# Multi-query attention with block turns on VectorE, and MLP rows normalised ahead

**Profiler page.** One profiled execution on the slowest core, in us unless ns is written; L12 is line 12 of the kernel. 1 busy time (PEld: TensorE's weight loads), 2 busy tenths in 40 slices (PEclk: granted clock), 3 DMA queues, 4 the chain that ended last, 5 costly groups with the idle time before them and its releaser, 6 DMA issues. The chain is left out here.

```text
span 1296.9 us, 22885 instructions
## 1 busy us (share of the span) xinstructions
PE 976.8 (75%) x7513; PEld 646.2 (50%) x7513; DVE 689.2 (53%) x2406; ACT 627.8 (48%) x1485; POOL 513.3 (40%) x421
## 2 busy tenths in 40 slices
PE   3788624388998867466899999995549078885997
PEld 2334302266666645244566666774549045553654
DVE  1666586378778547332344444453501258885443
ACT  1666445277777623111678877782038034441110
POOL 2010028566566400000344444452242539996111
PEclk8899955599999969788799999999569579997999
DMA  4000000000000041701000000000021100001000
GB/s 99 1 1 0 1 1 1 8 2 2 2 0 1 2 134 36 215 1 52 1 9 10 10 8 8 9 2 1 8 80 37 47 1 2 1 1 44 4 17 17
DMA packets 39327, 28.33 MB, mean 22 GB/s; under 512 B 8497, under 2 KB 35010, under 8 KB 39234
## 3 DMA queue, kind: packets, MB, share of 16 engines
q1 hardware_dynamic: 38210, 25.06, 7.0%
q0 software_dynamic: 1024, 2.10, 0.6%
HBM read 22.04 MB, written 5.11 MB: 21 GB/s over the span
## 5 line engine op out<-in xcount | busy, mean ns | idle before, releaser
L1075 POOL TENSOR_TENSOR l2a_probs<-l2a_probs,l2a_inverse 128x1024 f32<-128x1024 f32 x64 | 121.1, 1893 | 140.8 <-DVE l2a_inverse L1311 140.8
L1329 DVE CUSTOM_DVE_ANT_0 l2a_masked<-l2a_scores,l2a_mask 128x256 f32<-128x256 f32 x256 | 93.3, 421 | 133.0 <-PE l2a_scores L1184 127.2
L1271 ACT ACTIVATE l2a_probs<-l2a_masked,l2a_minus_max 128x256 f32<-128x256 f32 x256 | 126.2, 497 | 4.4 <-DVE l2a_minus_max L1329 4.3
L2839 POOL TENSOR_TENSOR l1a_probs<-l1a_probs,l1a_minus_max 128x512 f32<-128x512 f32 x96 | 97.6, 1040 | 62.5 <-DVE l1a_minus_max L3128 62.5
L3128 DVE CUSTOM_DVE_ANT_0 l1a_probs<-l1a_scores,l1a_mask 128x256 f32<-128x256 f32 x256 | 91.9, 420 | 15.7 <-PE l1a_scores L2914 11.3
L1261 ACT ACTIVATE l2a_probsT<-l2a_turned 128x1024 f32<-128x1024 f32 x64 | 65.6, 1024 | 56.3 <-PE l2a_turned L1149 54.0
L559 ACT ACTIVATE l0a_probs<-l0a_scores 128x1024 f32<-128x1024 f32 x64 | 62.3, 1021 | 32.6 <-PE l0a_scores L470 32.6
L2067 POOL TENSOR_TENSOR l3a_probs<-l3a_probs,l3a_inverse 128x1024 f32<-128x1024 f32 x32 | 75.5, 2360 | 0.0
L1184 PE MATMUL l2a_scores<-l2a_kT,l2a_qT 64*128 64x256 f32 x512 | 74.5, 410 | 0.6 <-ACT l2a_values L1242 0.6
L1161 PE MATMUL l2a_out_sums<-l2a_probsT,l2a_values 128*64 128x256 f32 x512 | 69.4, 392 | 4.0 <-ACT l2a_probsT L1261 3.3
L3043 ACT ACTIVATE l1a_probsT<-l1a_turned 128x512 f32<-128x512 f32 x96 | 54.2, 601 | 33.5 <-PE l1a_turned L2932 33.2
(11 more groups left out here) (358 smaller groups left out, 2180.0 us busy)
## 6 DMA issues: line engine op xcount, KB each, us to landing
route_w<-in_L_ffn_w SPq DMA_DIRECT2D x1, 2048.0 KB, 13.3
route_w<-in_L_ffn_w SPq DMA_DIRECT2D x4, 512.0 KB, 9.1
l2a_mask<-in_mask_BxSxS_ff SPq DMA_DIRECT2D x8, 256.0 KB, 2.8
route_slots_in<-route_zeros SPq DMA_DIRECT2D x1, 1472.0 KB, 7.1
route_slots_out<-l2r_y SPq DMA_DIRECT2D x23, 64.0 KB, 1.5
l1f_w_gate<-in_L_ffn_w SPq DMA_DIRECT2D x1, 1408.0 KB, 6.6
l1f_w_up<-in_L_ffn_w SPq DMA_DIRECT2D x1, 1408.0 KB, 10.6
l2r_rows<-route_slots_in SPq DMA_DIRECT2D x5, 256.0 KB, 4.9
```

Of the source, the lines that this page charges most:

```text
L1075: pool.tensor_tensor(buf, buf, inverse[:, u % 4, :].unsqueeze(2).to_broadcast([P, G, S]), ALU.mult).then_inc(scaled, 1)
L1271: last = act.activation(probs[:, u % 4, j, :], masked[:, u % 2, j, :], ACT.Exp, scale=-1.0, bias=minus_max[:, u % 2, j:j + 1], accum_out=s ...
L1329: last = dve.tensor_tensor_reduce(out=masked[:, u % 2, j, :], in0=scores[u % 2][:, j, :], in1=mask[:, par, u // 4, :], scale=-1.0, scalar= ...
L2839: pool.tensor_tensor(rows, rows, minus_max[:, r % 2, 2 * s:2 * s + 2].unsqueeze(2).to_broadcast([P, 2, S]), ALU.subtract).then_inc(lowered, 1)
```

**Starting point.**

- time, median of 3 runs: 1297.38 us (1292.6 to 1301.27)
- the profiled execution: 1298.68 us, its span 1296.9 us, mean granted clock 0.872
- PE, DVE, ACT, POOL busy: 75%, 53%, 48%, 40% of the span
- l2f_up products: from 524.6 to 598.9 us
- l2a_masked (first and last start): 625.5 and 882.0 us

**Computes.**

```python
scale = DIM_HEAD ** (-0.5)                    # 16 heads of width 64, b = 8, n = j = 256
xn = layer_norm(x, ln_g, ln_b)
cn = layer_norm(context, cln_g, cln_b)
q = (xn @ Wq).reshape(b, n, HEADS, DIM_HEAD).transpose(0, 2, 1, 3) * scale
k, v = jnp.split(cn @ Wkv, 2, axis=-1)
sim = jnp.einsum('bhid,bjd->bhij', q, k) + mask[:, None, :, :]
attn = jax.nn.softmax(sim, axis=-1)
out = jnp.einsum('bhij,bjd->bhid', attn, v)
out = out.transpose(0, 2, 1, 3).reshape(b, n, INNER) @ Wout
val, gate = jnp.split(xn @ W1, 2, axis=-1)
out = out + jax.nn.silu(gate) * val @ W2      # added to x
```

**Modification.** The common function for attention with its switch is replaced by one that serves this layer alone. VectorE turns the probabilities of a unit in blocks of 32x32 straight into SBUF, two units behind; TensorE's 128x128 turns and ScalarE's copy of them go. The value products then contract 32 keys at a time: four row groups of the array write four PSUM banks, each in two column halves, and those of four units are one piece of work that is issued in two halves. ScalarE copies the four banks out. The scores of two of a unit's four heads keep two buffers, those of the other two (`scores_odd`) have one. The context is read where it lies, the values are projected transposed and turned on VectorE, and all loops are unrolled. The weights of the attention are loaded during the MLP. In the MLP the order of normalising, turning and units is another, and the affine columns are loaded from ScalarE's queue.

```diff
-def phase_softmax_attention(nc, sh, multi_query):
...
-        def run(rows_early, rows_late, unit, finish):
+        def run(rows_early, rows_late, turn, unit, finish):
             rows_early(X, 0)
+            rows_late(X, 0)
+            turn(X, 0)
             rows_early(X, 1)
-            rows_late(X, 0)
+            rows_early(CONTEXT, 0)
+            rows_late(CONTEXT, 0)
             for g in range(NG):
-                for c in range(C):
-                    unit(K * g + c)
-                    if c == 0:
-                        rows_early(CONTEXT, g)
-                        if g + 1 < NG:
-                            rows_late(X, g + 1)
-                    if c == 1 and g:
-                        finish(g - 1)
-                    if c == 2:
-                        if g + 2 < NG:
-                            rows_early(X, g + 2)
-                        rows_late(CONTEXT, g)
+                more = g + 1 < NG
+                unit(K * g)
+                if more:
+                    rows_late(X, g + 1)
+                unit(K * g + 1)
+                if g + 2 < NG:
+                    rows_early(X, g + 2)
+                if g:
+                    finish(g - 1)
+                turn(CONTEXT, g)
+                unit(K * g + 2)
+                if more:
+                    turn(X, g + 1)
+                    rows_early(CONTEXT, g + 1)
+                unit(K * g + 3)
+                if more:
+                    rows_late(CONTEXT, g + 1)
             finish(NG - 1)
...
-            with nc.allow_non_contiguous_dma(reason="affine columns"):
-                for j, n in enumerate(("ln_g", "ln_b", "cln_g", "cln_b")):
-                    sp.dma_start(affine[:, j:j + 1], sh.dram["L2_xattn_" + n].rearrange("(d o) -> d o", o=1)).then_inc(affine_loaded, 16)
             sp.dma_start(w1[:, :], sh.dram["L2_xattn_W1"]).then_inc(w_loaded, 16)
             sp.dma_start(ctx_rows[:, :, :], sh.dram["ctx_1024"].rearrange("b (q p) d -> p (b q) d", p=P)).then_inc(ctx_loaded, 16)
             sp.dma_start(w2[:, :, :], sh.dram["L2_xattn_W2"].rearrange("(c p) d -> p c d", p=P)).then_inc(w_loaded, 16)
+            mq.load(sp, sh)
             rw.load(sp, sh)
...
+            with nc.allow_non_contiguous_dma(reason="affine columns"):
+                for j, n in enumerate(("ln_g", "ln_b", "cln_g", "cln_b")):
+                    act.dma_start(affine[:, j:j + 1], sh.dram["L2_xattn_" + n].rearrange("(d o) -> d o", o=1)).then_inc(affine_loaded, 16)
...
+class MultiQueryWeights(Phase):
...
+    def load(self, sp, sh):
+        DH = self.DH
+        sp.dma_start(self.wq[:, :], sh.dram["L2_xattn_Wq"]).then_inc(self.w_loaded, 16)
+        for j in range(2):
+            sp.dma_start(self.wk[:, DH * j:DH * (j + 1)], sh.dram["L2_xattn_Wkv"][:, 0:DH]).then_inc(self.w_loaded, 16)
+        sp.dma_start(self.wv[:, :], sh.dram["L2_xattn_Wkv"][:, DH:2 * DH]).then_inc(self.w_loaded, 16)
+        sp.dma_start(self.wo[:, :, :], sh.dram["L2_xattn_Wout"].rearrange("(c p) d -> p c d", p=P)).then_inc(self.w_loaded, 16)
+def phase_multi_query_attention(nc, sh, mq):
+    H, G, U, DH, R = 16, 4, 8, 64, 32
+    C = H * DH // P
+    J = S // R
+    I = P // R
+    FC = 6
+    KEYS, VALUES = 1, 5
+    after = ["F0", "F1", "F2", "T0", "F3", "F4", "F5", "T1"]
...
+        probsT = ph.sbuf("probsT", [P, QT, U // QT, G, S])
...
+        scores_even = [ph.psum(f"scores_even{i}", [P, 2, S]) for i in range(2)]
+        scores_odd = ph.psum("scores_odd", [P, 2, S])
+        out_sums = ph.psum("out_sums", [P, I, 512])
+        side = ph.psum("side", [P, 512])
...
+        def bank_of(u, j):
+            return scores_odd[:, j - 2, :] if j >= 2 else scores_even[u % 2][:, j, :]
+        def run(eng, front, unit, late, finish, tail):
+            before = None
+            for k in range(FC):
+                front(0, 0, True, k, before)
+                before = ("F", k, 0)
+            for b in range(NB):
+                par, first = b % 2, b == 0
+                for u in range(U):
+                    unit(b, par, u, first)
+                    for name in after[u].split():
+                        kind, k = name[0], int(name[1])
+                        if kind == "F" and b + 1 < NB:
+                            front(b + 1, 1 - par, False, k, before)
+                            before = ("F", k, b + 1)
+                        if kind == "T" and not first:
+                            tail(b - 1, 1 - par, k, before)
+                            before = ("T", k, b - 1)
+                    late(b, par, u, first)
+            finish(NB - 1, (NB - 1) % 2)
+            for k in range(QT):
+                tail(NB - 1, (NB - 1) % 2, k, before)
+                before = ("T", k, NB - 1)
...
+        def quarter_due(work, b, par, u, first):
+            if u == 6:
+                work(b, par, 0, 0)
+            elif u % 2 == 0 and not first:
+                work(b - 1, 1 - par, min(u // 2, 1), (1, 0, 1)[u // 2])
...
+            def scale(b, par, u):
+                pool.wait_ge(inverted, U * b + u + 1)
+                buf = probs[:, u % 4, :, :]
+                pool.tensor_tensor(buf, buf, inverse[:, u % 4, :].unsqueeze(2).to_broadcast([P, G, S]), ALU.mult).then_inc(scaled, 1)
...
+                elif k == VALUES:
+                    if not later(b):
+                        pe.wait_ge(tiled, 1)
+                    for half in range(2):
+                        last = pe.matmul(side[:, S * half:S * (half + 1)], wv_tiles[:, half, :, :].rearrange("p i d -> p (i d)"),
+                                         sh.cnT_all[:, S * b:S * (b + 1)], start=True, stop=True)
+                else:
+                    c = 2 * max(k - 1, 0)
+                    for j in range(2):
+                        last = pe.matmul(side[:, S * j:S * (j + 1)], mq.wq[:, P * (c + j):P * (c + j + 1)],
+                                         sh.xnT_all[:, S * b:S * (b + 1)], start=True, stop=True)
+                last.then_inc(front_filled, 1)
+            def value_products(b, par, q, part):
+                if part == 0:
+                    pe.wait_ge(turned_done, U * b + 4 * (q + 1))
+                    if q == 0:
+                        pe.wait_ge(front_copied, FC * (b + 1))
+                    if b or q:
+                        pe.wait_ge(mixed_ready, QT * b + q)
+                for j in range(J // 2 * part, J // 2 * (part + 1)):
+                    for c in range(2):
+                        for i in range(I):
+                            rows = slice(R * i, R * (i + 1))
+                            last = pe.matmul(out_sums[DH * c:DH * (c + 1), i, 0:2 * P], values[rows, par, j, :],
+                                             probsT[rows, q, :, 2 * c:2 * c + 2, R * j:R * (j + 1)],
+                                             start=(j == 0), stop=(j == J - 1))
+                if part:
+                    last.then_inc(summed, 1)
+            def unit(b, par, u, first):
+                q, g = u // 4, u % 4
+                if u == 0:
+                    pe.wait_ge(front_copied, FC * (b + 1) - 1)
+                if not (first and u == 0):
+                    pe.wait_ge(odd_read, U * b + u)
+                if not (first and u < 2):
+                    pe.wait_ge(max_ready, U * b + u - 1)
+                for s in range(2):
+                    for odd in range(2):
+                        rows = slice(DH * odd, DH * (odd + 1))
+                        last = pe.matmul(bank_of(u, 2 * odd + s), qT[rows, par, 2 * g + s, P * q:P * (q + 1)],
+                                         kT[rows, par, :], start=True, stop=True)
+                last.then_inc(scored, 1)
+            def late(b, par, u, first):
+                quarter_due(value_products, b, par, u, first)
+            def finish(b, par):
+                value_products(b, par, 0, 1)
+                for part in range(2):
+                    value_products(b, par, 1, part)
...
+            def copy_out(b, par, q, part):
+                if part == 0:
+                    return
+                act.wait_ge(summed, QT * b + q + 1)
+                if q == 0 and b >= 2:
+                    act.wait_ge(tail_filled, QT * (b - 1))
+                act.activation(mixedT[:, par, q, :, :].rearrange("p c (i q) -> p i c q", i=I),
+                               out_sums[:, :, 0:2 * P].rearrange("p i (c q) -> p i c q", c=C), ACT.Copy).then_inc(mixed_ready, 1)
+            def late(b, par, u, first):
+                act.wait_ge(max_ready, U * b + u + 1)
+                if not (first and u < 4):
+                    act.wait_ge(turned_done, U * b + u - 3)
+                for j in (2, 3, 0, 1):
+                    last = act.activation(probs[:, u % 4, j, :], masked[:, u % 2, j, :], ACT.Exp,
+                                          scale=-1.0, bias=minus_max[:, u % 2, j:j + 1], accum_out=sums[:, u % 4, j:j + 1])
+                last.then_inc(exp_done, 1)
+                quarter_due(copy_out, b, par, u, first)
...
```

(181 more changed lines are left out.)

396 lines of the change are left out of this document (10 added, 386 removed).

**Estimate beforehand.** TensorE was taken to bound the attention and to wait for VectorE's rows in the MLP. Attention 25, MLP 18 and attention's start 5 us off gave 1297 - 25 - 18 - 5 = 1249 us; predicted 1250 us, range 1222 to 1284 us.

**Effect.** The edit saved 7.0% of the run time.

The changed kernel takes 1206.47 us (median of four runs, 1205.8 to 1207.07) beside 1296.61 us for the kernel before: a ratio of 0.9304, with a 95% interval of 0.9271 to 0.9336.

What follows compares the result with a forecast made beforehand.

Steps and rivals of the forecast that it cites:

- That TensorE bounds the attention and waits in the MLP: TensorE busy for all 60 us read in the attention; in the MLP waiting about 3.8 us before most turns of rows.
- The price of the small value products: Attention: 2,048 records of 32 rows by 64 columns at an estimated 45 ns each, 92 us in all.
- The share of the relief that reaches the end: Attention: about half of TensorE's relief was counted on to shorten the path, 25 us off.
- the 5 us for the wider value projection: Attention: the wider value projection gives some 5 us of TensorE's relief back.
- That ScalarE no longer matters: Attention: ScalarE loses its copies and no longer matters; no time of its own was given.
- The MLP's term: MLP: some nine waits of 2.4 to 3.8 us shrink to under a microsecond, the first stay; 18 us off.
- The start of the attention: Attention's start: 4.8 us of TensorE waiting for its weights; the term gives 5 us.
- The feared case: Attention: column halves don't run together, 135 ns a record, 276 us, kernel about 1411 us; slower by over 1%: chance 0.07.

**Why the prediction was wrong: the direction held, three terms were too small.**

The changed kernel took 1206.47 us where 1250 us were predicted, 90 us less than before and not 47.

**The main cause** is that TensorE, which was busy for 256.7 of the attention's 258.8 us, was relieved, and most of that relief became time. Its busy time there fell to 197.4 us, by 59 us, and the stage shrank by 49.6 us. When the turns that the change takes off TensorE were put back as work whose result nobody reads, and nothing else, the kernel took 1245.76 us and the attention 37.3 us more than in the changed kernel, so about three quarters of the 49.6 us returned. The second part is the MLP: its new order alone, with the attention left as it was, gave 35.7 us (1262.74 us beside 1298.41 us).

**That TensorE bounds the attention and waits in the MLP** was right. TensorE was busy for all 60 us of a stretch read in the attention, and in the MLP it stood 3.8 us before five of its seven later turns of rows.

**The price of the small value products** was set too high: 45 ns a record was estimated from products in quarters of the array, 92 us for 2,048 records. They took 66.1 us, 32 ns each; a burst of 64 takes 1.98 us. Eight tiles of 32 by 64 run side by side, if the order lets them: with the two column halves issued one after the other the same burst took 2.90 us and the kernel 1229.01 us. The estimate mixed the quarters' 69 ns for 256 columns with 40 ns for 128 columns, and both hold the length of the burst's last record. These bursts of records of 256 columns, the first two of the kernel before and the last of the changed one, show what is left without it:

```profile
61.43 1.07 PE L453 MATMUL l0a_out_sums<-l0a_probs,l0a_v_one 128*32 128x256 f32 x16
...
703.61 1.08 PE L1161 MATMUL l2a_out_sums<-l2a_probsT,l2a_values 128*64 128x256 f32 x8
```

```profile
709.62 1.98 PE L2934 MATMUL l2a_out_sums<-l2a_probsT,l2a_values 32*64 32x256 f32 x64
```

One such record alone is 0.38 us long. Without it the others follow each other every 100 ns in halves of the array, every 46 ns in quarters and every 25 ns in tiles of 32 by 64 (with the column halves apart every 40 ns). That is 200, 184 and 203 ns divided by two, four and eight tiles at once, an estimate that the trace of the kernel before would have allowed. The Trainium skill, page TensorEngine Tiling (Array Packing), section Tiling Modes, lists 32x64 as eight tiles that work in parallel; these 25 ns agree with that.

**The share of the relief that reaches the end** was the step that failed furthest: about half was guessed, 25 us of 42, with no row behind it. It was 49.6 of 59 us. The guess gave too much weight to VectorE, which now shares TensorE's loop: its load rose to 83% of a stretch of 160 us, which leaves it room for the turns, and it holds the pace only some of the time. The price of that coupling is real but small: TensorE has 5 us idle in the same 160 us. The sum of groups was no exact measure of the relief either. With the small products at 66 us it would have given 69.9 + 3.3 - 5 = 68 us, where TensorE's busy time fell by 59, as groups overlap at their ends; the 5 us for the wider value projection were right (keys and values together took 10.9 us before and 15.6 us after).

**That ScalarE no longer matters** was nearly right. With its copies put back as work, 67 us of them, the kernel took 1213.26 us, 6.8 us more, with ScalarE busy for 159.5 of 160 us; without its relief the gain would have stopped some 7 us short.

**The MLP's term** was 18 us and was mis-sized, in three ways. TensorE's idle time behind the first up product summed to 25.5 us, 24.0 of it in seven waits for rows (nine were assumed), and 24.1 us went, since TensorE now finds every tile of rows ready and not merely ready sooner. The same 220 records also ran in 47.9 us and not 54.7, as the mean granted clock of the phase went from 0.88 to 0.95: bursts of up products that had run wholly or in part at 1.2 GHz, each behind a wait of 3.8 us or more, ran at 2.4 GHz, all but the first of them, which is about 5 us of the 6.8 by the bursts' own lengths (eight records took 5.77 us at a granted clock of 0.62 and 3.60 us at 1.00). The prediction had no term for it. And the first up product began 2.9 us sooner behind the phase before (16.5 and 13.6 us behind the start of that phase's last products). This is the wait for its weights, 7.77 us before and 5.01 after, while the wait for the first rows hardly changed (5.78 and 5.61 us). The loads of the affine columns no longer stand ahead of the weights' on the same queue, where issuing the four took 1.9 us (511.7 to 513.6 us); that this is the reason wasn't tried alone.

**The start of the attention** was set at 5 us. The stretch from the MLP's end to the first scores became 3.8 us shorter; with the attention's loads left as they were, behind the new MLP, TensorE still waited 4.97 us for its query weights.

**The feared case**, that the small products cost 135 ns each and the time is about 1411 us, did not come: they cost a quarter of that.

What stays open: with turns and copies both put back the kernel takes 1247.3 us, and its attention, at 250.1 us from the first scores to the last mask, is still 8.7 us quicker than the old one's 258.8 us. The value products account for 3 us of it (69.4 against 66.1 us); whether the rest is the shorter line of units in flight, fewer handovers or the turns' new place wasn't tried. Nor is it shown what VectorE alone costs: an operation of 128x512 a unit added there made the kernel 45.8 us slower, but it took 1.17 us in the mean beside GpSimd's scaling and 0.40 us without it, and the granted clock fell to 0.93 in that run.

**What to carry to other kernels.**

When one engine is busy for all of a stretch and the others for half of it, count work that is taken off it at most of its price up to the point where the next engine is full, and look at which that is: here 59 us of relief gave 49.6 us, and the next to fill was VectorE, not ScalarE, which had the larger load before. Read the relief as busy time of the whole engine and not as the sum of groups, which overlap. Small matmuls in tiles of the array are paid by how many tiles the issue order keeps busy at once, not by their count alone: with row groups innermost and the column halves next, 2,048 records cost less than 512 large ones. An MLP whose TensorE waits a few microseconds before each turn can pay twice, here 24 us in the waits and about 5 us in the clock, so order the rows' work a unit or two ahead.

**What the runs showed of the hardware that was not expected.**

VectorE's added operation on 128x512 took 1,194 ns at the median, but 396 ns at the least. Both rows below are from that run; the first such operation began before GpSimd's scaling, the second in the middle of one.

```profile
585.44 0.40 DVE L3061 TENSOR_SCALAR l2a_spare<-cnT_all 128x512 f32<-128x512 f32 x1
...
585.61 1.98 POOL L2896 TENSOR_TENSOR l2a_probs<-l2a_probs,l2a_inverse 128x1024 f32<-128x1024 f32 x1 [14.20 <-DVE l2a_inverse L3031]
...
587.84 1.89 POOL L2896 TENSOR_TENSOR l2a_probs<-l2a_probs,l2a_inverse 128x1024 f32<-128x1024 f32 x1 [0.25 <-DVE l2a_inverse L3031]
...
588.81 1.20 DVE L3061 TENSOR_SCALAR l2a_spare<-cnT_all 128x512 f32<-128x512 f32 x1
```

The second ended at 590.01 us, 0.28 us after GpSimd's operation did (589.73 us), and so did all 62 that ran beside one, by 0.27 to 0.30 us: it looks as if they got through only once GpSimd was done, and the profile counts the wait as busy time. As all of them began about 0.98 us behind the scaling's start, this run can't tell a full stop from a slower pace. The Trainium skill, page SBUF — State Buffer, section Who interferes with whom, says that VectorE in a two-port mode and GpSimd take a common pair of ports for a whole instruction and the other one waits; the two durations agree with it. The block turns do not suffer: with GpSimd's scaling beside them all 64 took between 1,211 and 1,245 ns in the changed kernel. The masked maxima, which read PSUM, took 413 to 421 ns at the median in every run.

The two orders of the same 64 products, 1.98 and 2.90 us, differ by less than the twofold that four tiles in place of eight would suggest; what shares the array in the slower order the trace doesn't show.
